# The rounding rest of a gelu: both feature halves subtracted on VectorE, none on GpSimd

**Profile.** One profiled execution on the slowest core, in us unless ns is written; L12 is line 12 of the kernel. 1 busy time (PEld: TensorE's weight loads), 2 busy tenths in 40 slices (PEclk: granted clock), 3 DMA queues, 4 the chain that ended last, 5 costly groups with the idle time before them and its releaser, 6 DMA issues.

```text
span 405.1 us, 10117 instructions
## 1 busy us (share of the span) xinstructions
PE 356.7 (88%) x4152; PEld 248.9 (61%) x4152; DVE 273.7 (68%) x670; ACT 205.4 (51%) x397; POOL 238.1 (59%) x306
## 2 busy tenths in 40 slices
PE   0344499989999999989999999989999999999994
PEld 0222145667777655667887556668877455777772
DVE  2699667687744777786744877778555777546445
ACT  4456612366777603366768413367677303556551
POOL 7699901778889411879889213789889012235530
PEclk9999999999999999999999999999999999999999
DMA  7964212130030143030030333110030600000002
GB/s 257 375 141 87 35 20 78 34 104 2 0 53 0 30 130 108 2 105 0 2 53 0 48 112 107 49 59 2 1 51 2 152 8 3 3 0 2 1 2 104
DMA packets 17373, 23.51 MB, mean 58 GB/s; under 512 B 1837, under 2 KB 14253, under 8 KB 16942
## 3 DMA queue, kind: packets, MB, share of 16 engines
q1 hardware_dynamic: 16592, 22.03, 20.1%
q10 hardware_dynamic: 734, 0.83, 0.7%
HBM read 14.46 MB, written 4.19 MB: 46 GB/s over the span
## 4 chain that ended last, share of the span: by engine, by line
PE 58%; DVE 21%; POOL 8%; ACT 4%; DMA 3%; issue 3%; SPq 0%; POOLq 0%; DVEq 0%; ACTq 0%
PE bank L739 15%; PE bank L773 6%; PE bank L839 5%; PE bank L847 5%; PE bank L878 5%; PE bank L792 4%; PE bank L865 4%; PE bank L884 4%; PE bank L796 3%; DMA tab<-in_tables 3%; POOL rs L272 3%; POOL u_lo L282 3%; DVE st L555 3%; DVE xstat L512 2%; DVE minus_mean L517 2%
## 5 line engine op out<-in xcount | busy, mean ns | idle before, releaser
L270 POOL TENSOR_TENSOR ve<-mv,eps 128x2 f32<-128x2 f32 x64 | 14.6, 228 | 124.9 <-DVE mv L561 124.4
L739 PE MATMUL bank<-q_wide,kT 128*64 128x512 f32 x256 | 70.8, 627 | 7.7 <-DVE w L697 7.7
L839 PE MATMUL bank<-w,h 128*128 128x256 f32 x192 | 56.3, 380 | 0.0
L362 ACT ACTIVATE zn<-bank,rs 128x256 f32<-128x256 f32 x96 | 40.2, 470 | 30.6 <-POOL rs L272 30.6
L583 DVE TENSOR_TENSOR shared<-bank,const 128x512 f32<-128x512 f32 x64 | 44.1, 690 | 16.8 <-PE bank L739 16.5
L555 DVE BATCH_NORM_STATS2 st<-bank 128x6 f32<-128x256 f32 x96 | 36.5, 422 | 27.9 <-PE bank L847 27.9
L370 ACT ACTIVATE u_exact<-bank 128x256 f32<-128x256 f32 x32 | 12.2, 383 | 84.1 <-PE bank L773 84.1
L623 DVE SCALAR_TENSOR_TENSOR h<-bank,vec,h 128x512 f32<-128x512 f32 x48 | 33.8, 745 | 30.0 <-PE bank L884 30.0
L847 PE MATMUL bank<-w,h 128*128 128x256 f32 x192 | 53.9, 379 | 0.0
L272 POOL TENSOR_TENSOR rs<-ve,minus_half 128x2 f32<-128x2 f32 x64 | 50.6, 791 | 5.0
L238 POOL TENSOR_TENSOR k_prod<-ctx,tab 128x512 f32<-128x512 f32 x32 | 41.6, 1300 | 15.5 <-DMA ctx<-in_ctx 15.3
(11 more groups left out here) (82 smaller groups left out, 711.9 us busy)
## 6 DMA issues: line engine op xcount, KB each, us to landing
x<-in_x SPq DMA_DIRECT2D x8, 512.0 KB, 3.8
ctx<-in_ctx SPq DMA_DIRECT2D x8, 512.0 KB, 4.8
q_wide<-qT SPq DMA_DIRECT2D x64, 64.0 KB, 2.4
out<-zn SPq DMA_DIRECT2D x8, 512.0 KB, 4.5
tab<-in_tables SPq DMA_DIRECT2D x2, 1024.0 KB, 11.3
shared<-in_scales SPq DMA_DIRECT2D x2, 768.0 KB
x<-in_qweights SPq DMA_DIRECT2D x1, 1024.0 KB, 16.0
zn<-in_qweights SPq DMA_DIRECT2D x1, 512.0 KB, 14.3
```

Source lines behind the costliest of these rows:

```text
L739: last = pe.matmul(bank[i % 2][c * C:(c + 1) * C, :], kT[:, s, f, cols], q_wide[:, s, f, :, cols], start=True, stop=True)
L839: pe.matmul(out, hT[s][:, 0, t * P:(t + 1) * P], w1[:, blk, 0, :], start=False, stop=False, skip_group_check=True)
```

**Starting point.**

| | before |
|---|---|
| median of 3 runs | 405.65 us (405.17 to 405.74) |
| the profiled execution's own time | 406.88 us |
| its span | 405.1 us |
| PE matmul busy | 356.7 us, 88% |
| DVE busy | 273.7 us, 68% |
| ACT busy | 205.4 us, 51% |
| POOL busy | 238.1 us, 59% |
| granted TensorE clock, mean | 0.998 of full |
| chain that ended last, by engine | PE 58%, DVE 21%, POOL 8%, ACT 4%, DMA 3% |

**Reference program.**

```python
h = x
for blk in range(3):
    i0, i1 = (2 * blk, 2 * blk + 1)
    y = _qlora_linear(h, qweights[i0], scales[i0], biases[i0], lora_a[i0], lora_b[i0])
    y = _layernorm(y, ln_gamma[blk], ln_beta[blk])
    y = jax.nn.gelu(y, approximate=False)
    y = _qlora_linear(y, qweights[i1], scales[i1], biases[i1], lora_a[i1], lora_b[i1])
    h = y + h
```

**Patch.** POOL's subtraction is removed; DVE subtracts both feature halves in all six steps, the second one directly after the first, ahead of the statistics of the other slot's second half.

```diff
@@ gpsimd
-            def u_rest(p, blk, s):
-
-                n = (BLOCKS * p + blk) * SLOTS + s
-                pool.wait_ge(u_gelu, 2 * NF * n + 4)
-                pool.tensor_tensor(u_lo[:, 1], u_exact[:, 1], u_hi[:, 1].bitcast(F32),
-                                   ALU.subtract).then_inc(u_lo_ready[1], 1)
-
...
                         inverse_std(p, ln_event(blk + 1, s, 0))
-
-                        if s == 1:
-                            u_rest(p, blk, 0)
-                        elif blk >= 1:
-                            u_rest(p, blk - 1, 1)
                         inverse_std(p, ln_event(blk + 1, s, 1))
@@ vector
-            def u_rest(p, blk, s, f=0):
+            def u_rest(p, blk, s, f):
 
                 n = (BLOCKS * p + blk) * SLOTS + s
                 dve.wait_ge(u_gelu, 2 * NF * n + NF + f + 1)
...
                             y1_statistics(p, blk + s, 1 - s, range(0, 1))
-                            u_rest(p, blk, s)
+                            for f in range(NF):
+                                u_rest(p, blk, s, f)
                             y1_statistics(p, blk + s, 1 - s, range(1, 2))
```

**Forecast.** TensorE, busy 88% of the span, was taken to bound the stage. About 4 us gained (1.0 us per pair, four pairs), less perhaps 1 us taken back, led to 402.6 us, range 400.2 to 405.3.

**Outcome.** Change in run time: -1.1%.

The changed kernel takes 401.37 us (median of 6 runs, 400.78 to 403.09), the kernel before, timed beside it, 405.76 us: a ratio of 0.9892, 95% interval 0.9874 to 0.9910. That is 4.4 us faster. The time lies inside the range that was given (400.2 to 405.3) and 1.2 us under the 402.6 us that was predicted.

A forecast was written before the change was run, and what follows sets the result against it.

The forecast's parts named there:

- The main cause: At the rest's last matmuls PE waits for POOL's second half; DVE would deliver it before PE arrives, about 4 us gained.
- Exposed time, not the operation's length: POOL's whole 20 x 1286 ns was never exposed; only PE's stand at the rest's last matmuls returns, about 1.0 us per pair.
- two conditions together: On POOL the subtraction takes 1286 ns against DVE's 692 and waits behind the first half's variance work.
- The sizes by step: Gain per pair at the five places: about 0.5, 0.1, 0.3, 0.1 and 0 us, over four pairs about 4 us.
- The second half's statistics pushed back by 0.69 us: On DVE these start about 0.69 us later behind the added 692 ns subtraction, but had slack.
- At about the same moment: POOL's variance work for the second half would start about when it did before, though its statistics start 0.69 us later.
- About 1 us given back by POOL standing through two subtractions: First half's root up to 0.69 us later, second half's normalisation about 0.4 us late; perhaps 1 us lost over the run.
- The other side: First normalisations reach PE 0.4 us late at all twenty places: 8 us lost against 4 gained, 409.6 us; chance of slower 0.11.

**Why the prediction was right, and where its sizes were off.**

**The main cause.** The kernel before lost time at the last four matmuls of each second layer, because the second half of the rounding rest reached PE late from POOL. With DVE subtracting that half, all 20 waits of the weight loads for POOL's result (8.4 us in total) are gone and the five steps of a pair in which POOL had subtracted gave 4.82 us over the four pairs in the profiled execution; by the timed runs the kernel went from 405.76 to 401.37 us. With a subtraction of the same size put back on POOL, for which nobody waits, 402.49 us were measured, so most of the gain (3.2 of 4.4 us by the timed runs, 2.8 of 4.8 by the steps) does not come from relieving POOL.

**Exposed time, not the operation's length: right.** The prediction said that 20 times 1286 ns was never exposed and that only PE's stand at those matmuls counted. The measured gain is 4.4 us of 25.7.

**Why the half came late: two conditions together.** The prediction named both, POOL's longer operation (1286 against 692 ns) and its place behind the inverse root that POOL makes for the layer norm of the first half of the other sequence's tokens. With the place kept and POOL's part cut to 732 ns (DVE taking the other 256 columns) the kernel took 400.78 us: the length is one half of the cause. Shortening it gave back 3.6 us in a pair's first four steps, over the four pairs, where the whole change gave 4.5; the total was as good because the fifth step gave 1.08 us instead of 0.31. With POOL's subtraction untouched, and only four small DVE operations for the next pair's variance moved to where DVE is idle, it took 403.43 us against 406.57: the two large stalls, in the first step of the first and of the second block, shrank by 1.55 and 0.94 us over the four pairs. So the other half is a chain that the prediction did not follow to its beginning: DVE's preparation of the next pair, then the statistics, then POOL's root, then the subtraction, then PE. The last pair, which prepares no next pair, shows the same: there each step gained only 0.06 to 0.12 us. The chain reaches one link further back, to POOL itself. DVE's mean of the next pair's x, two elements wide, took 1.20 us ahead of these statistics (178.29 to 179.49 us in the second pair), beside a POOL multiply that ended at 179.47 us; elsewhere in the same trace it takes 0.17 us. No run moved that multiply, so what this link costs is not shown.

**The sizes by step: right in order, a quarter to a third too small where large.** The prediction put about 0.5, 0.1, 0.3, 0.1 and 0 us per pair on the five steps, in their order. The means over the first three pairs were 0.66, 0.13, 0.43, 0.12 and 0.08 us: 1.43 us instead of 1.0. It read PE's idle time of 0.49 us as the loss; the four matmuls in that step took 1.83 us before and 1.09 after, 0.74 us. Part of the wait does not show as idle time, because the profile draws the matmul in front with a modelled length of 0.40 us, while unhindered matmuls of this group start about 0.23 us apart. It also counted the last pair like the others; that pair gave 0.52 us. The two errors pull against each other: 4.82 us against 4.

**The second half's statistics pushed back by 0.69 us: right, and free.** The layer-norm statistics of the second half of the tokens start behind DVE's second subtraction, but POOL had been reaching them no earlier before. In the third block of the second pair the second half's variance step on POOL began 4.64 us after the rounded gelu before (217.15 less 212.51 us) and 4.55 after (213.13 less 208.58 us). "At about the same moment" was too cautious for the first block's first step: there it began 5.27 us after the rounded gelu before and 4.86 after.

**About 1 us given back by POOL standing through two subtractions: wrong.** This is the step that failed. The prediction let the first half's inverse root wait up to 0.69 us longer, so that the second half's normalisation in the third block would come about 0.4 us late. In that block of the second pair the root took 1.15 us before and after, and ended 0.09 us before DVE's second subtraction did (212.00 against 212.09 us). In the first block's first step its end did come later, by 0.32 us measured from the start of DVE's first subtraction (1.83 against 1.51 us), and in the second step by 0.55 us (1.83 against 1.28). But PE's matmuls hardly waited longer for the normalisation, and its weight loads 0.6 us longer in all (us in total, times, longest; first before, then after):

```profile
PEld bank L865 <- ACT zn L362: 3.3, 6, 0.6
PE bank L865 <- ACT zn L362: 1.8, 5, 0.4
```

```profile
PEld bank L854 <- ACT zn L350: 3.9, 8, 0.7
PE bank L854 <- ACT zn L350: 1.9, 5, 0.5
```

Dropping that term, and taking the measured 4.8 us, leaves 400.8 us from the 405.65 us that the prediction started from; the median is 401.37. The gain of 4 us that the prediction put too low and the 1 us that it took off needlessly err to the same side, and the range held both.

**The other side.** The slow case, POOL held out in every block and 8 us lost, needed the first normalisations to reach PE late in every step. None did: of the five waits of PE's matmuls after the change, four lie at the second normalisation in the third block (0.43 to 0.45 us each, before 0.39 to 0.40) and one, of 0.18 us, as long as before, ahead of the last pair's first block.

**The two engines' prices alone.** The subtraction costs 1286 ns on POOL and 692 ns on DVE, 1.86 times. The Trainium skill (GPSIMD Engine Reference, "Engine selection") sends elementwise work on two inputs to VectorE and calls GpSimd about twice as slow; this case's trace agrees. By that ratio alone 20 x 0.594 = 11.9 us would have come back, an estimate from the rows; 4.4 did.

What stays open: how much of the 0.4 us between the 4.82 us of the places and the 4.39 us of the medians is the collision told below and how much is scatter between executions; the interval of the ratio (3.7 to 5.1 us) holds both.

**What to carry to other kernels.**

When an operation is late, follow the engine's queue back before moving it: here a 2-element root, held by statistics, held by preparation of the next pair, made a 1.29 us subtraction late. Moving the subtraction gave 4.4 us, splitting it between two engines as much, and moving four tiny operations ahead of it 2.4 us by the steps. A move between engines is worth the stall that it ends, read from one step's timeline to the next, and not the busy time that it saves. Small preparatory operations go to stretches where their engine waits anyway; put between the mean and the statistics of another step, they took the gain back.

**What the runs showed of the hardware that was not expected.**

A tiny DVE operation can take as long as a large POOL operation beside it. In the third pair's retention of the changed kernel DVE's two-element `nm` began 0.03 us after POOL's 128x512 multiply and took 1.25 us:

```profile
250.37 1.28 POOL L238 TENSOR_TENSOR k_prod<-ctx,tab 128x512 f32<-128x512 f32 x1
...
250.40 1.25 DVE L552 SCALAR_TENSOR_TENSOR nm<-mv,minus_half 128x2 f32<-128x2 f32 x1
251.58 0.68 DVE L571 TENSOR_TENSOR shared<-bank,const 128x512 f32<-128x512 f32 x1
...
252.31 0.43 PE L762 MATMUL bank<-shared,v_chunk 128*32 128x64 f32 x16 [0.86 <-DVE shared L571]
```

In the kernel before it began 0.05 us ahead of the same multiply and took 0.16 us:

```profile
254.42 0.16 DVE L564 SCALAR_TENSOR_TENSOR nm<-mv,minus_half 128x2 f32<-128x2 f32 x1
254.47 1.29 POOL L238 TENSOR_TENSOR k_prod<-ctx,tab 128x512 f32<-128x512 f32 x1
```

PE stood 0.86 us for it, nearly all of the 0.95 us that this execution lost in that retention part. The order was decided by less than 0.1 us, so it need not recur: in the traces of the kernel before and of the five other kernels run the longest `nm` was 0.50 us. But the like recurs elsewhere: in the kernel before, the three pairs that prepare a next one each have DVE's two-element mean at 1.20 us beside a POOL multiply that began about 0.1 us ahead of it, against 0.17 us where it runs alone. The other way round, POOL's `ve` took 0.55 us beside a DVE subtraction where it takes 0.20 alone. The Trainium skill (SBUF — State Buffer, "SBUF: two separate sides") describes a port pair shared by the two engines that the first to start holds for its whole instruction while the other blocks; for a DVE operation with two inputs in SBUF this holds against a POOL operation that reads SBUF. The rows of `nm` and `ve` agree with it. They show in addition that POOL's short operation did not have to wait out two back-to-back DVE subtractions: the root of the third block (1.15 us) ended at 212.00 us, before the second of them did at 212.09.
